# The last chunk of a graph kernel on one core: real edges turned into three sets of eight, pad-only sets not fetched

### What is the reference?

```python
def _sage_conv(x, src, dst, W_l, b, W_r, num_nodes):       # layer 0, two of them: SAGE1, SAGE2
    aggr = _mean_aggregate(x, src, dst, num_nodes)         # segment_sum(x[src], dst) / count
    return aggr @ W_l + b + x @ W_r
...
aggr = jax.ops.segment_sum(x[src], dst, num_segments=x.shape[0])    # layer 1: GIN
...
x_i = x[dst]                                               # layer 2: EDGE
x_j = x[src]
feat = jnp.concatenate([x_i, x_j - x_i], axis=-1)
msg = feat @ W.T + b
out = jax.ops.segment_max(msg, dst, num_segments=x.shape[0])
...
e_rowsum = jax.ops.segment_sum(edge_e, row, num_segments=n)         # layer 3: GAT, row = src, col = dst
h_prime = jax.ops.segment_sum(edge_e[:, None] * Wh[col], row, num_segments=n)
...
edge_index = jnp.stack([src, dst])
x = _layernorm(x + _L0_gnn_ref(x, edge_index, ...), axis=-1)        # and so on, four times
```

### What does the change do?

The host turns the places of the last chunk, so that edge number e of it stands in set e // 128 at partition e % 128 (before: partition e // 8, set e % 8). The 320 real edges then fill sets 0 to 2; sets 3 to 7 hold pads alone. In the last chunk of a pass GpSimd issues three indirect DMAs instead of eight, in EDGE, where a chunk is laid out in two halves of four sets and the places are not turned, four. The sets that are not fetched keep the rows of an earlier chunk; their one-hot columns point at the pad node. The last lap of the gather loop is written out behind the loop, the count that SyncE waits for is lowered accordingly, and the load of the sorted words ahead of GAT becomes two: 195 chunks as before, and the last chunk set by set, word by word. TensorE, VectorE and ScalarE do the same work on the last chunk as before.

```diff
--- before.py
+++ after.py
@@ -35,6 +35,9 @@
 HALVES = 2
 Q = J // HALVES
 LAPS = CHUNKS // RING
+IN_LAST = N_EDGES - (CHUNKS - 1) * CHUNK
+LAST_SETS = -(-IN_LAST // P)
+LAST_HALVES = -(-IN_LAST // (CHUNK // HALVES))
 ROW = D + 2
 G = 2
 GROUPS = BLOCKS // G
@@ -272,9 +275,19 @@
             {n: sem(f"{w}_{n}") for n in ("sage1", "sage2", "gin1", "gin2", "gin3", "edge", "gat")}
             for w in ("fed", "turned", "copied", "mixed", "used", "stored"))
 
-        idx_src = {q: by_chunk(A["src"]) for q in (SAGE1, SAGE2, GIN)}
+        idx_src = {q: by_chunk(A["src_placed"]) for q in (SAGE1, SAGE2, GIN)}
         idx_src[GAT] = by_chunk(col_dram)
         table = {SAGE1: A["x"], SAGE2: h1_rows, GIN: x1_rows, EDGE: z_rows, GAT: wh_rows}
+
+        def last_sets(q):
+
+            return LAST_HALVES * Q if q == EDGE else LAST_SETS
+
+        def sets_to(q, r, lap):
+
+            less = [J - last_sets(w) if r == RING - 1 else 0 for w in range(q + 1)]
+            last = isinstance(lap, int) and lap == LAPS - 1
+            return J * (q * LAPS + lap + 1) - sum(less[:q]) - (less[q] if last else 0)
 
         def settle(engine):
 
@@ -331,7 +344,7 @@
 
             def announce(q, r, lap):
 
-                sp.wait_ge(gathered[r], 16 * J * (q * LAPS + lap + 1))
+                sp.wait_ge(gathered[r], 16 * sets_to(q, r, lap))
                 sp.sem_inc(S["chunks_here"], 1)
 
             def feed_gathers(q):
@@ -347,7 +360,7 @@
                     stage_idx(q, r, r)
 
             first_idx(SAGE1)
-            dst = A["dst_before"][1:EDGES + 1]
+            dst = A["dst_placed"]
             firsts = dst.rearrange("(c e) -> c e", e=CHUNK)
             with nc.allow_non_contiguous_dma(reason="one word per chunk"):
                 load(samp[:, 0:1], firsts[1:P + 1, 0:1], "samples_loaded")
@@ -425,7 +438,10 @@
             by_place = by_chunk(sorted_dram.rearrange("e o -> (e o)"))
             load(pair_ring[:, :, :], by_place[:, 0:RING, :], "first_words")
             sp.wait_ge(mixed["gat"], GROUPS)
-            load(as_chunks(words), by_place, "words_loaded")
+            load(as_chunks(words)[:, 0:CHUNKS - 1, :], by_place[:, 0:CHUNKS - 1, :], "words_loaded")
+            with nc.allow_non_contiguous_dma(reason="last chunk set by set"):
+                load(as_chunks(words)[:, CHUNKS - 1, :],
+                     sorted_dram[EDGES - CHUNK:EDGES, :].rearrange("(j p) o -> p (j o)", p=P), "words_loaded")
             firsts = sorted_dram.rearrange("(c e) o -> c (e o)", e=CHUNK)
             with nc.allow_non_contiguous_dma(reason="one word per chunk"):
                 load(samp[:, 0:1], firsts[1:P + 1, 0:1], "sorted_samples")
@@ -465,9 +481,9 @@
             pool.iota(iota_i[:, :], [[1, STEPS]], base=0, channel_multiplier=0).then_inc(S["iotas"], 1)
             pool.iota(part_i[:, :], [[1, 1]], base=0, channel_multiplier=1).then_inc(S["iotas"], 1)
 
-            def gather_chunk(q, r):
+            def gather_chunk(q, r, sets=J):
                 cols = ROW if q == GAT else D
-                for j in range(J):
+                for j in range(sets):
                     pool.indirect_dma_start(
                         ring[:, r * J + j, 0:cols], None, table[q],
                         bass.IndirectOffsetOnAxis(idx_ring[:, r, j:j + 1], 0)).then_inc(gathered[r], 16)
@@ -479,20 +495,27 @@
                     gather_chunk(q, r)
                 if q != EDGE:
                     pool.wait_ge(S["src_tabled" if q == GAT else "tabled"], 2)
-                with pool.Fori(1, LAPS) as lap:
+                def refill(r, lap, sets=J):
+
+                    pool.wait_ge(idx_here[r], 16 * (q * LAPS + lap + int(q != GAT)))
+                    if q == EDGE:
+
+                        pool.wait_ge(row_stored[r], 16 * HALVES * lap)
+                    else:
+
+                        side = int(q == GAT)
+                        n = pool.value_load(steps_to[0:1, side, ds((lap - 1) * RING + r, 1)],
+                                            min_val=1, max_val=STEPS)
+                        pool.wait_ge(S["steps_done"], n + WALKS_BEFORE[q] * STEPS)
+                    pool.sem_inc(S["pool_turn"], 1)
+                    gather_chunk(q, r, sets)
+
+                with pool.Fori(1, LAPS - 1) as lap:
                     for r in range(RING):
-                        pool.wait_ge(idx_here[r], 16 * (q * LAPS + lap + int(q != GAT)))
-                        if q == EDGE:
-
-                            pool.wait_ge(row_stored[r], 16 * HALVES * lap)
-                        else:
-
-                            side = int(q == GAT)
-                            n = pool.value_load(steps_to[0:1, side, ds((lap - 1) * RING + r, 1)],
-                                                min_val=1, max_val=STEPS)
-                            pool.wait_ge(S["steps_done"], n + WALKS_BEFORE[q] * STEPS)
-                        pool.sem_inc(S["pool_turn"], 1)
-                        gather_chunk(q, r)
+                        refill(r, lap)
+                for r in range(RING - 1):
+                    refill(r, LAPS - 1)
+                refill(RING - 1, LAPS - 1, last_sets(q))
 
             gathers(SAGE1)
             pool.wait_ge(stored["sage1"], 16 * BLOCKS)
@@ -1565,7 +1588,7 @@
             dve.wait_ge(S["p_turned"], 1)
             v.tensor_copy(lot_a.rearrange("p b f -> p (b f)")[0:BLOCKS, 0:P], ps[0:BLOCKS, SIDE_BANK - 1, 0:P]
                           ).then_inc(S["p_row"], 1)
-            dve.wait_ge(S["words_loaded"], 16)
+            dve.wait_ge(S["words_loaded"], 16 * 2)
             v.tensor_scalar(words_dst, words, (1 << DST_SHIFT) - 1, None, ALU.bitwise_and).then_inc(S["words_ready"], 1)
             dve.wait_ge(S["words_ready"], 1)
             link(v.tensor_scalar(words, words, DST_SHIFT, (1 << DST_SHIFT) - 1,
@@ -1626,9 +1649,15 @@
 
     x, src, dst = flat(x), flat(src), flat(dst)
     pad = np.full(EDGES - N_EDGES, PAD_NODE, src.dtype)
+
+    def placed(a):
+        return np.concatenate([a[:-CHUNK], a[-CHUNK:].reshape(J, P).T.reshape(-1)])
+
     arrays = {
         "x": np.concatenate([x, np.zeros((NODES - N_NODES, D), x.dtype)]),
         "src": np.concatenate([src, pad]),
+        "src_placed": placed(np.concatenate([src, pad])),
+        "dst_placed": placed(np.concatenate([dst, pad])),
         "dst_before": np.concatenate([np.full(1, -1, dst.dtype), dst, pad]),
         "W1_l": flat(L0_gnn_W1_l), "W1_r": flat(L0_gnn_W1_r),
         "W2_l": flat(L0_gnn_W2_l), "W2_r": flat(L0_gnn_W2_r),
```

### Where does the old version spend its time?

The page is one execution under the profiler, slowest core; times in us unless marked ns, Lnnn a source line. Parts: engine busy times, 40 slices in busy tenths (PEclk is TensorE's granted clock), DMA queues, the critical chain, the costliest instruction groups (busy, mean ns, idle before and its releaser), DMA issues. The chain is left out here.

```text
span 10434.0 us, 118292 instructions
## 1 busy us (share of the span) xinstructions
PE 4947.7 (47%) x25243; PEld 4584.6 (44%) x25244; DVE 4078.6 (39%) x6298; ACT 1648.5 (16%) x4570; POOL 7579.6 (73%) x7979
## 2 busy tenths in 40 slices
PE   4455466544445664444455543333333144444442
PEld 4444455544445554444444443333333144444442
DVE  4555522322222443222223322222222666666666
ACT  0111111000000110000000211111111144444443
POOL 7777777777777777777777547777777467777776
PEclk7676677766666776666677755565666666676666
DMA  4222222222222222222222135555555332222222
GB/s 95 53 54 54 58 62 64 56 53 53 53 53 56 63 64 52 53 53 53 53 54 54 42 94 132 132 132 132 132 133 126 82 52 54 54 54 54 54 54 50
DMA packets 814746, 736.19 MB, mean 71 GB/s; under 512 B 384195, under 2 KB 661626, under 8 KB 814106
## 3 DMA queue, kind: packets, MB, share of 16 engines
q0 software_dynamic: 254016, 522.34, 20.7%
q1 hardware_dynamic: 492336, 167.80, 7.0%
q10 hardware_dynamic: 68176, 43.12, 1.3%
HBM read 595.62 MB, written 137.01 MB: 70 GB/s over the span
## 5 line engine op out<-in xcount | busy, mean ns | idle before, releaser
L562 PE MATMUL ps<-ring,onehot 128*128 x18880 | 3664.0, 375 | 3846.0 <-SPq L335 2738.6
L562 PEld LDWEIGHTS ps<-ring,onehot 128*128 128x128 f32 x18880 | 3450.9, 283 | 4042.9 <-issue 4042.7
L471 POOL DMA_INDIRECT ring<-z_rows,idx_ring x1568 | 1479.8, 944 | 661.1 <-issue 477.7
L471 POOL DMA_INDIRECT ring<-wh_rows,idx_ring x1568 | 1481.0, 945 | 597.1 <-issue 473.5
L471 POOL DMA_INDIRECT ring<-h_rows,idx_ring x1568 | 1479.9, 944 | 495.9 <-issue 477.5
L471 POOL DMA_INDIRECT ring<-x_rows,idx_ring x1568 | 1479.9, 944 | 495.3 <-issue 477.5
L471 POOL DMA_INDIRECT ring<-in_x,idx_ring x1568 | 1486.1, 948 | 478.8 <-issue 475.9
L1103 DVE SCALAR_TENSOR_TENSOR onehot<-key,first_node,ps 128x1024 f32<-128x1024 f32 x1180 | 1508.5, 1279 | 729.1 <-issue 702.7
L1115 DVE TENSOR_TENSOR acc<-acc,ps 128x129 f32 x1180 | 337.4, 286 | 3218.6 <-PE ps L562 3208.7
L1508 DVE TENSOR_TENSOR_SCAN work<-onehot,work,ps 128x1024 f32<-128x1024 bf16 x195 | 457.7, 2347 | 1455.2 <-PE ps L565 1455.2
L565 PE MATMUL ps<-ident,ring 128*128 128x128 f32 x1568 | 385.9, 428 | 1208.8 <-SPq L335 1208.8
(11 more groups left out here) (182 smaller groups left out, 3179.1 us busy)
## 6 DMA issues: line engine op xcount, KB each, us to landing
max_rows<-ring SPq DMA_DIRECT2D x392, 256.0 KB, 4.0
onehot<-starts_dram SPq DMA_DIRECT2D x196, 256.0 KB, 3.7
ring<-in_x,idx_ring POOLq DMA_INDIRECT x1568
ring<-h_rows,idx_ring POOLq DMA_INDIRECT x1568
ring<-x_rows,idx_ring POOLq DMA_INDIRECT x1568
ring<-z_rows,idx_ring POOLq DMA_INDIRECT x1568
ring<-wh_rows,idx_ring POOLq DMA_INDIRECT x1568
idx_ring<-in_src SPq DMA_DIRECT2D x784, 4.0 KB
```

Source lines behind the costliest of these rows:

```text
L471: pool.indirect_dma_start(ring[:, r * J + j, 0:cols], None, table[q], bass.IndirectOffsetOnAxis(idx_ring[:, r, j:j + 1], 0)).then_inc(gath ...
L562: return nc.tensor.matmul(o, lhsT, rhs, start=start, stop=stop)
```

### What were the times without the change?

| | |
|---|---|
| time, median of 3 runs | 10438.07 us (10437.44 to 10439.24) |
| profiled execution, its own time | 10435.81 us |
| its span in the profile | 10434.0 us |
| granted TensorE clock, mean | 0.668 of full speed |
| busy: POOL (GpSimd) | 7579.6 us, 73% |
| busy: PE (TensorE matmul) | 4947.7 us, 47% |
| busy: DVE (VectorE) | 4078.6 us, 39% |
| busy: ACT (ScalarE) | 1648.5 us, 16% |
| indirect DMAs of the five passes | 5 x 1568, mean 944 to 948 ns each |
| software DMA queue | 254,016 packets, 522.34 MB, 20.7% of 16 engines |

### What was expected?

GpSimd's gathers were taken to set each pass's pace, with consumers limiting the gain at the end and VectorE limiting GAT; 18 + 4.5 + 1.1 - 2 = 21.6 us, taken as 20, gave 10418 us, range 10409 to 10428.

### What happened to the run time?

Change in run time: -0.21%.

| | before | after |
|---|---|---|
| time, median of 18 runs each | 10437.5 us (10433.09 to 10440.94) | 10415.8 us (10411.93 to 10417.38) |
| ratio, 95% interval | | 0.9979 (0.9973 to 0.9985) |
| profiled execution, its own time | 10435.81 us | 10411.93 us |
| its span | 10434.0 us | 10410.1 us |

The kernel became 21.7 us faster, 0.21%; the profiled executions are 23.9 us apart. The profiled execution of after was the fastest of its 18, 3.9 us under their median; that of before lies 1.7 us under its own. So differences between the two traces add up to 2.2 us more than the timed one.

A forecast was written before the change was run, and what follows sets the result against it.

The forecast's parts named there:

- GpSimd's pace and what fraction of it counts: Each pass: gathers every 1.25 us set the pace; 24 fewer free 30.0 us, counting only as far as consumers allow.
- SAGE1, SAGE2 and GIN: Ends of three passes: SAGE1 surely gains 3.05 us, up to 7.7 if TensorE keeps its clock; 6 each, 18 us.
- EDGE: EDGE's end: it waits 9.12 us for its last chunk, so most of four gathers' 5.0 us is gained: 4.5 us.
- GAT: GAT's end: VectorE is the limit at 4.9 us a step, so only 1.1 us is gained.
- The load of the words: Sorted words ahead of GAT: 1,024 single words replace 128 short runs, costing 1.3 us, taken as 2 with second issue.
- The sum: Whole kernel: 18 + 4.5 + 1.1 - 2 = 21.6 us gained; 20 taken as likeliest because the clock is uncertain.

The follow-up runs named there:

- EDGE's part alone: Against the kernel before, only EDGE's last chunk cut to four sets, last lap written out, places not turned, words loaded by one DMA: 10422.9 us, ratio 0.9994.

### Why was the prediction right, and where its terms were off?

The forecast was 10418 us, with a range of 10409 to 10428; measured were 10415.8, against 10437.5 before. It held a gain of over 0.2% less likely (0.43) than a time within 0.2% (0.54); the measured 0.21%, with an interval of 0.15% to 0.27%, lies on that border.

The main cause of the outcome: GpSimd issues 24 gathers of 1.25 us fewer, 30 us in all, and the last chunk of each pass comes that much earlier, but in four of the five passes it then overtakes the work on the chunk before, which ends the pass instead. A step is TensorE's work on one pair of a chunk and a block of nodes. In the first pass (SAGE1) the first step on the last chunk began 3.2 us earlier, where five gathers less offer 6.2; in EDGE, where TensorE stood waiting for the last chunk, all four gathers counted. So 21.7 us came out of 30.

**GpSimd's pace and what fraction of it counts: right, and shown.** The forecast said that the gathers left out count only until the last chunk arrives ahead of the steps on the chunk before. With five sets of the last chunk fetched in these four passes instead of three the kernel took 10429.8 us and with one set 10428.0 us, on one chip, where 16 gathers lie between them, worth 20 us if each gave its 1.25 us. The one with one set leaves out real edges and is there for the comparison alone. With all eight sets fetched and everything else of the change kept, it took 10456.7 us there, slower than the kernel before (10444.2 us) (in the profiled executions of the two, 6.0 us slower). So the time comes from the gathers left out, and in these four passes from the first three of them; turned places, the written-out lap and the split load give none.

**SAGE1, SAGE2 and GIN: mis-sized, 18 us forecast, 15.1 us in the two traces.** The forecast worked out SAGE1 (3.05 us of certain gain, up to 7.7 us if TensorE kept its clock) and took 6 us for each. SAGE1 gave 7.9 us: its last three steps ran at 1.95 us each instead of 3.80, 3.65 and 1.95, and the granted clock between them was 1.00 instead of 0.50 and 0.62. SAGE2 gave 3.1 and GIN 4.1. What failed is carrying SAGE1's number over. In SAGE2 two of the three last steps were short already before (1.95 and 2.05 us), and the steps there stand 3.63 us apart, not 3.06; TensorE waits up to 0.4 us in each for the one-hot matrix of VectorE, which also does a layer norm there (that the norm sets the distance isn't shown). In GIN they took 2.80, 2.47 and 2.05 us before and 2.05 each after, so there was less clock to win. And part of SAGE1's number is the trace's: in a kernel that fetched all eight sets there and left only EDGE's out, SAGE1's stage was 2.9 us shorter than in the kernel before, with its second step on the last chunk at 1.95 us. The granted clock ahead of the third step was 1.00 there, with all eight sets fetched. Against that trace the change gives SAGE1 5.0 us.

**EDGE: sized too small, 4.5 us forecast, 7.6 us in the two traces.** The forecast counted the four gathers and took the lag behind the last one as given. In the kernel before the last chunk came 5.42 us behind the start of its last gather, against 2.6 us for the chunk before it, since its last four sets fetched one and the same pad row 128 times each. Without those sets the lag is 4.07 us, 1.35 us less; the pass of gathers is shorter by 5.4 us, and 0.8 us lies behind. With pads that fetch different rows, and all eight sets, the lag was 2.59 us. EDGE's part alone made its stage 2205.3 us, against 2213.6 before and 2206.0 with the whole change; timed, it gave 5.6 us, which its interval doesn't separate from nothing. Part of the 7.6 us is the trace's here too: in the kernel that fetched all eight sets in every pass, EDGE's stage took 2211.3 us and the lag was 5.03 us. Against that trace the gain is 5.3 us.

**GAT: the mechanism right, the size small.** The forecast took 1.1 us (its own rows give 1.0), because VectorE's 4.9 us for a step, not the gathers, hold GAT's last steps. The score of the first step on the last chunk now comes 4.88 us behind the one before it and no longer waits for the chunk. The stage was 2119.0 us (before 2120.2), 2119.6 in a second trace of the changed kernel, and 2117.6 in the one that leaves only EDGE's sets out and fetches all eight in GAT, so that no gain stands out from its spread.

**The load of the words: a cost forecast that isn't there.** 2 us were taken for 1,024 single words instead of 128 runs. VectorE waited 36.35 us for the load instead of 36.33; from the issue of the load to VectorE's use of it it is 37.7 us instead of 37.3, so at most about 0.4 us. The Trainium skill, in the page "DMA: Bandwidth & Descriptors", section "Rules for kernel authors", says that a last dimension that isn't contiguous becomes one descriptor for each element. The trace agrees with the count (912 packets more on SyncE's queue); what they cost is too little to be seen in the wait.

**The sum.** That the forecast's terms add up to 21.6 us and 21.7 us were measured is in part luck. By the traces the terms are 15.1 us for the three passes (2.9 less than forecast), 7.6 for EDGE (3.1 more), 1.2 for GAT and nothing for the load (2 us of cost that wasn't there): 23.9 us, of which the timed difference showed 21.7, as the profiled execution of the changed kernel was the fastest of its 18. The gain isn't the same everywhere either: in another group of runs the changed kernel took 10411.9 us beside 10428.5, 16.6 us less, and the kernel before stood at 10428.5, 10437.5 and 10444.2 us in three groups of runs.

**What stays open.** On the chip where the kernel before took 10444.2 us, the timed executions of the three kernels with turned places were 15 to 16 us above their own profiled ones (10429.8 and 10413.5 us with five sets), and on another chip the changed kernel showed no such shift (10411.9 and 10412.8). One trace from that chip, of the kernel before with pads that fetch different rows, shows GpSimd's gathers about 2 ns further apart than the others, 2.4 to 3.4 us in a pass. That is of the right size, 14.5 us for five passes, but no trace of the shifted executions exists, so it isn't shown that this is their cause, nor what sets the interval.

### What carries over to other kernels?

Work left out at the end of a paced loop pays only until the data arrive ahead of the consumers' work on the piece before; read that point from the timeline (in SAGE1 about 3 us, two and a half of the five gathers), pass by pass, because the same code with another consumer gives another number. Padding at the end of a gather should either not be fetched or point at different rows: here its shared row held EDGE's last chunk back by 2.8 us. Where effects are a few microseconds in ten thousand, compare traces stage by stage and have more than one trace of each kernel: the clock at the end of one pass alone moved a stage by 2.9 us.

### What did the runs show of the hardware?

- Indirect DMAs whose 128 rows are one and the same row land late. Behind the start of a chunk's last gather the data were there after 2.6 us in EDGE for the chunk before the last, 5.0 to 5.4 us with four such sets at the end, 5.3 to 6.0 us in the other passes with five of them, and 2.59 us in EDGE once the pads fetched different rows. With 48 of the 128 rows the same in each of the last four sets it was 3.7 to 4.1 us (EDGE, five traces). The Trainium skill, in "DMA: Bandwidth & Descriptors", section "Latency and other measured facts", tells of copies whose parallel rows lie apart by 4 MiB and run at half the rate, with the guess that they meet in one channel of the memory. Whether rows that coincide meet in the same way isn't shown: the runs here show the slowness, not where it arises.
- GpSimd's mean interval between two gathers of the SAGE2 pass was 1.2482 to 1.2485 us in seven traces and (3943.8 - 1984.0) / 1567 = 1.2507 us in the eighth, where it was 1.2505 us in GIN and EDGE. What sets it is open.
- TensorE's clock at the end of SAGE1 differed between executions that did the same there: the second of three steps of 16 matmuls took 3.65 us in one and 1.95 us in the other. Ahead of the first one TensorE had waited 2.77 us in the one and 2.55 us in the other; from the first to the second the granted clock was 0.50 and 0.66, from the second to the third 0.62 and 1.00.
